# A graph-attention kernel: the adjacency read by GpSimd's converting queue, masks made four blocks at a time

**Profile.** How to read it: one execution, slowest core, us unless ns; L and a number is a source line. 1 busy time by engine, 2 the same in 40 slices (tenths; PEclk the granted TensorE clock), 3 DMA queues, 4 the chain that set the end, 5 groups by cost and what they waited for, 6 DMA issues and landing times.

```text
span 3582.9 us, 87038 instructions
## 1 busy us (share of the span) xinstructions
PE 3272.5 (91%) x36670; PEld 1458.1 (41%) x36670; DVE 3235.1 (90%) x5051; ACT 3172.8 (89%) x3225; POOL 205.4 (6%) x158
## 2 busy tenths in 40 slices
PE   3299999999999998999999999989999999998997
PEld 3033333333333333444444444334444444445776
DVE  5899999999999689899999997998999999978887
ACT  5699989999899878899999999988999999987675
POOL 0000000000000000000000000100000000000333
PEclk9599999999999999999999999999999999999998
DMA  9887878888788311111222222111222111223663
GB/s 316 312 309 275 296 263 283 292 278 294 258 284 287 125 60 60 60 72 72 72 72 72 72 72 72 72 60 60 74 82 72 72 72 72 74 82 140 224 246 94
DMA packets 124231, 548.83 MB, mean 153 GB/s; under 512 B 21440, under 2 KB 25536, under 8 KB 91072
## 3 DMA queue, kind: packets, MB, share of 16 engines
q1 hardware_dynamic: 121776, 541.18, 43.1%
q10 hardware_dynamic: 2064, 2.10, 0.3%
HBM read 474.02 MB, written 69.21 MB: 152 GB/s over the span
## 4 chain that ended last, share of the span: by engine, by line
PE 43%; DVE 18%; ACT 17%; issue 17%; DMA 3%; SPq 1%; POOL 0%; DVEq 0%; ACTq 0%; POOLq 0%
PE banks L1199 17%; ACT prob L609 11%; PE banks L1186 10%; DVE scrap L781 9%; PE banks L1299 7%; ACT banks L598 4%; DVE banks L857 4%; PE banks L1207 3%; DMA ring<-in_adj 3%; PE banks L1174 3%; DVE ring L942 2%; ACT ring L514 1%; PE banks L1122 1%; ACT rows L519 1%; PE banks L1163 1%
## 5 line engine op out<-in xcount | busy, mean ns | idle before, releaser
L781 DVE CUSTOM_DVE_ANT_0 scrap<-ring,t_row 128x1024 int8<-128x1024 int8 x1536 | 1814.6, 1222 | 10.8 <-ACT t_row L615 6.5
L1199 PE MATMUL banks<-prob,h_mem 128*64 128x512 f32 x6144 | 1621.4, 608 | 43.7 <-ACT prob L609 25.3
L1186 PEld LDWEIGHTS banks<-big_diag,ring 128*64 128x64 fp8e4 x24576 | 761.2, 110 | 773.8 <-issue 434.9
L857 DVE SCALAR_TENSOR_TENSOR banks<-rows,nb_col 128x1024 f32<-128x1024 f32 x678 | 873.4, 1292 | 217.4 <-ACT prob L609 146.6
L1186 PE MATMUL banks<-big_diag,ring 128*64 128x128 bf16 x24576 | 974.3, 222 | 91.5 <-DVE banks L857 91.1
L609 ACT ACTIVATE prob<-banks,at_col 128x1024 f32<-128x1024 f32 x858 | 953.8, 1113 | 77.9 <-PE banks L1186 73.4
L598 ACT ACTIVATE banks<-rows,tb_col 128x1024 f32<-128x1024 f32 x858 | 958.5, 1117 | 8.2
L609 ACT ACTIVATE prob<-banks,t_col 128x1024 f32<-128x1024 f32 x678 | 752.1, 1109 | 71.0 <-PE banks L1186 70.5
L1199 PEld LDWEIGHTS banks<-prob,h_mem 128*64 128x64 f32 x6144 | 308.0, 137 | 181.3 <-ACT prob L609 113.9
L1174 PEld LDWEIGHTS banks<-rows_sb,sel 3*128 3x128 bf16 x1716 | 80.6, 91 | 709.8 <-ACT banks L598 580.7
L514 ACT ACTIVATE ring<-ring 128x1024 int8<-128x1024 int32 x292 | 306.5, 1050 | 70.5 <-DMA ring<-in_adj 70.5
(11 more groups left out here) (168 smaller groups left out, 1008.1 us busy)
## 6 DMA issues: line engine op xcount, KB each, us to landing
ring<-in_adj SPq DMA_DIRECT2D x512, 512.0 KB, 4.8
ring<-mask_bytes SPq DMA_DIRECT2D x192, 1024.0 KB, 4.8
mask_bytes<-ring SPq DMA_DIRECT2D x64, 1024.0 KB, 7.7
out_x<-x_cur SPq DMA_DIRECT2D x8, 256.0 KB, 3.7
prob<-in_L_gnn_a SPq DMA_DIRECT2D x6, 0.2 KB, 8.0
prob<-in_L_gnn_W SPq DMA_DIRECT2D x3, 16.0 KB, 8.2
x_cur<-in_x ACTq DMA_DIRECT2D x1, 0.2 KB, 13.2
prob<-in_L_gnn_U SPq DMA_DIRECT2D x1, 16.0 KB, 7.5
```

Source lines behind the costliest of these rows:

```text
L781: dve.tensor_tensor_reduce(scrap[:, no % 2, :], chunk(g)[:, b, :], t_row[:, W * c:W * c + W], 1.0, -3.0e38, ALU.add, ALU.max, part_max[:, ...
L857: dve.scalar_tensor_tensor(out=z(k), in0=rows[:, S % 2, 0, :], scalar=nb_col[:, lp, jb:jb + 1], in1=rows[:, v % 2, 1, :], op0=ALU.max, op1 ...
L1186: last = pe.matmul(into[F * i:F * i + F, P * b:P * b + P], edges8(g)[:, b, at:at + F], big_diag[:, :], start=False, stop=False, skip_group ...
L1199: last = pe.matmul(banks[F * h:F * h + F, 6, :], x_aug[:, jb, :], prob[:, k % PROBS, BANK * h:BANK * h + BANK], start=fresh, stop=False, s ...
```

**Timings so far.**

| what | us |
|---|---|
| median of 3 runs | 3590.21 |
| lowest and highest run | 3587.46, 3591.99 |
| the profiled execution | 3584.8 |
| its span in the trace | 3582.9 |
| TensorE, matmul busy | 3272.5 (91%) |
| VectorE busy | 3235.1 (90%) |
| ScalarE busy | 3172.8 (89%) |
| GpSimd busy | 205.4 (6%) |

**Task.**

```
h = x @ W;  e = leaky_relu((h @ a1)[:, None] + (h @ a2)[None, :])
e = where(adj > 0, e, -big);  p = softmax(e, axis=1)
x = layernorm(x + elu(p @ h))
```

**Modification.** The adjacency's loads move from SyncE's queue to GpSimd's, which converts int32 to int8 on the way, four blocks to a transfer, straight into the ring. The ring has twelve slots instead of ten (eleven later); the four int32 buffers are gone. ScalarE converts nothing. VectorE turns the 0/1 bytes into mask bytes in place, four blocks at a time taken as 1024 int32 words per partition: exclusive-or with 0x01010101, then a shift left by 6, so 0 is an edge and 64 none. It does so two blocks ahead of the first row maximum that reads them. The sign of the mask changes with it (`BIG`, `subtract` in the row maximum, `is_le` and `scale=-1.0` in the aggregation), and a small buffer that lay among the pieces moves to `rows_sb`.

```
-SLOTS0 = 10
-SLOTS = 11
-PIECES = 4
+SLOTS = 12
+HALF = 4
-NO_EDGE = -40
-BIG = 2.0 ** 90
+NO_EDGE = 64
+ONE_EACH = 0x01010101
+NO_EDGE_SHIFT = 6
+BIG = -2.0 ** 95
...
 @ SyncE
-            for n in range(SB * CH):
-                if n >= PIECES:
-                    block_there(sp, n - PIECES)
-                g, b = n // SB, n % SB
-                sp.dma_start(piece(n), adj_pieces[g // NS, g % NS, b, :, :]).then_inc(pieces_in[n % PIECES], 16)
-                if b == PIECES - 1 and g > 0:
-                    store(g - 1)
-            store(CH - 1)
+            for g in range(CH):
+                store(g)
...
 @ GpSimd
+            def load(g):
+                for h in range(2):
+                    if before_of[g] is not None:
+                        pool.wait_ge(mask_done, SB * (before_of[g] + 1))
+                        pool.wait_ge(stored[slot_of[g]], 16 * fills_of[before_of[g]])
+                    blocks = slice(HALF * h, HALF * h + HALF)
+                    pool.dma_start(chunk(g)[:, blocks, :], adj_chunks[g // NS, g % NS, :, blocks, :])\
+                        .then_inc(raw_in[slot_of[g]][h], 16)
+
+            load(0)
...
+            for g in range(1, SLOTS):
+                load(g)
...
+                    to_load = range(SB * S + SLOTS, min(SB * S + SLOTS + SB, CH)) if L == 0 else range(0)
+                    for g in to_load[:2]:
+                        load(g)
...
                     if S > 0:
                         power(S - 1)
+                    for g in to_load[2:]:
+                        load(g)
...
 @ ScalarE
-            for q in range(2 * NS):
-                to_bytes(q)
...
-                to_bytes(2 * NS + q)
-            for n in range(4 * NS, EARLY0):
-                to_bytes(n)
...
-                        if L == 0 and k + EARLY0 < SB * CH and not by_vector(k + EARLY0):
-                            to_bytes(k + EARLY0)
...
 @ VectorE
-                dve.tensor_tensor_reduce(scrap[:, no % 2, :], chunk(g)[:, b, :], t_row[:, W * c:W * c + W], 1.0, -3.0e38,
-                                         ALU.add, ALU.max, part_max[:, S % 2, b, c:c + 1]).then_inc(max_done, 1)
+                dve.tensor_tensor_reduce(scrap[:, no % 2, :], t_row[:, W * c:W * c + W], chunk(g)[:, b, :], 1.0, -3.0e38,
+                                         ALU.subtract, ALU.max, part_max[:, S % 2, b, c:c + 1]).then_inc(max_done, 1)
...
+            def to_bytes(m):
+                g, h = m // 2, m % 2
+                part = slice(HALF * W * h, HALF * W * h + HALF * W)
+                words = chunk(g).rearrange("p b w -> p (b w)")[:, part].bitcast(I32)
+                dve.wait_ge(raw_in[slot_of[g]][h], 16 * fills_of[g])
+                dve.tensor_scalar(words, words, ONE_EACH, NO_EDGE_SHIFT, ALU.bitwise_xor, ALU.logical_shift_left)\
+                   .then_inc(bytes_done, 1)
+
+            def bytes_before(n):
+                if n == 0:
+                    to_bytes(0)
+                if (n + LEAD) % HALF == 0 and n + LEAD < KT:
+                    to_bytes((n + LEAD) // HALF)
```

More of the change, by code:

```diff
@@ L23 @@
 LAYERS = 3
-SLOTS0 = 10
-SLOTS = 11
-PIECES = 4
+SLOTS = 12
+HALF = 4
 PROBS = 3
-EARLY0 = 72
 AHEAD0 = 71
@@ L51, in build @@
     Ws, As = (W0, W1, W2), (a0, a1, a2)
-    free = list(range(SLOTS0))
-    slot_of, before_of, fills_of, held, filled = [], [], [], {}, {}
+    slot_of = [g % SLOTS for g in range(4 * CH)]
+    before_of = [g - SLOTS if g >= SLOTS else None for g in range(4 * CH)]
+    fills_of, filled = [], {}
     for g in range(4 * CH):
[L57 to L66, removed]
+        way = (slot_of[g], g < CH)
+        filled[way] = filled.get(way, 0) + 1
+        fills_of.append(filled[way])
     def by_relu(k):
@@ L78, in build @@
         maxes_to.append((maxes_to[-1] if k else 0) + (not by_relu(k)))
[L81 to L87, removed]
     def two_part(S):
@@ L193, in build @@
         mask_dram = nc.dram_tensor("mask_bytes", [CH, P, SB * W], I8, kind="Internal")
-        adj_pieces = adj.rearrange("(s b p) (c w) -> s c b p w", p=P, b=SB, w=W)
+        adj_chunks = adj.rearrange("(s b p) (c w) -> s c p b w", p=P, b=SB, w=W)
         out_rows = out.rearrange("(s b p) f -> s p b f", p=P, b=SB)
@@ L206, in build @@
         spare = sb("spare", [P, NB * F + PROBS * W + 4 * W - SB * W - 2 * W], F32)
-        ring = sb("ring", [P, (SLOTS0 * SB + 4 * PIECES) * W], I8)
+        ring = sb("ring", [P, SLOTS * SB * W], I8)
         x_cur = sb("x_cur", [P, NB, F], F32)
@@ L247, in build @@
         den_t = e_o[:, :, :].rearrange("p b f -> p (b f)")
-        bytes_end = SLOTS0 * SB * W
         def chunk(g):
@@ L255, in edges8 @@
                 .rearrange("p (b w) -> p b w", b=SB)
[L257 to L262, removed]
+        t_rows = rows_sb[:, 0, :]
         big_tmp = rows[:, :, :, :].rearrange("p i k w -> p (i k w)").rearrange("p (b f) -> p b f", f=F)
@@ L276, in build @@
         low = [32 * h for h in range(2)]
+        t_low = [64, 96]
         parts_by = parts[:, :, 0:3 * PARTS].rearrange("p b (q r) -> p r q b", r=PARTS)
@@ L314, in build @@
         cleared = sem("cleared")
[L315 to L318, removed]
+        raw_in = [[sem(f"raw_in{i}_{h}") for h in range(2)] for i in range(SLOTS)]
+        bytes_done = sem("bytes_done")
+        stored = [sem(f"stored{i}") for i in range(SLOTS)]
         chunk_in = [sem(f"chunk_in{i}") for i in range(SLOTS)]
@@ L363, in block_there @@
         def block_there(engine, n):
[L364 to L367, removed]
+            engine.wait_ge(bytes_done, n // HALF + 1)
         def chunk_there(engine, g):
-            block_there(engine, SB * g + SB - 1)
-            block_there(engine, SB * g + SB - 2)
+            engine.wait_ge(bytes_done, 2 * g + 2)
         LOADS_IN = 16 * (3 * LAYERS + 1)
@@ L388, in store @@
                   .then_inc(stored[slot_of[g]], 16)
-            for n in range(SB * CH):
-                if n >= PIECES:
-                    block_there(sp, n - PIECES)
-                g, b = n // SB, n % SB
-                sp.dma_start(piece(n), adj_pieces[g // NS, g % NS, b, :, :]).then_inc(pieces_in[n % PIECES], 16)
-                if b == PIECES - 1 and g > 0:
-                    store(g - 1)
-            store(CH - 1)
+            for g in range(CH):
+                store(g)
             for g in range(CH, 4 * CH):
                 held_by = before_of[g]
-                if held_by is None:
-                    chunk_there(sp, CH - 1)
-                elif held_by < 3 * CH:
+                if held_by < 3 * CH:
                     sp.wait_ge(mask_done, SB * (held_by + 1))
@@ L506, in _ @@
             act.dma_start(x_cur[:, :, :], x.rearrange("(b p) f -> p b f", p=P)).then_inc(x_in, 16)
[L508 to L515, removed]
             def copy_fill(name, to, width):
@@ L534, in copy_t_row @@
                     act.wait_ge(fill_done, fill_no[("trow", L, c, 0)] + 1)
-                    if c == 0:
-                        chunk_there(act, CH - 1)
-                    for at in low:
+                    for at in t_low:
                         last = act.activation(t_rows[at:at + PARTS, :], misc_b[at:at + PARTS, 0:BANK], ACT.Copy)
@@ L692, in _ @@
                             act.wait_ge(agg_step, SB * (g - 1) + b + 1)
-                        act.activation(adj_f[:, b, :], chunk(at)[:, b, :], ACT.Relu, bias=1.0).then_inc(adj_done_a, 1)
+                        act.activation(adj_f[:, b, :], chunk(at)[:, b, :], ACT.Relu, bias=1.0, scale=-1.0).then_inc(adj_done_a, 1)
                     if jc > 0 and r == 0:
@@ L712, in _ @@
             then(dve.tensor_tensor(sel_col[:, 0:2], sel_col[:, 0:2], sel_col[:, 2:4], ALU.add))
+            for at in t_low:
+                then(dve.tensor_reduce(sel_col[:, 2:3], ident[:, at:at + PARTS], AX_X, ALU.add))
+                then(dve.tensor_tensor(sel_col[:, 0:1], sel_col[:, 0:1], sel_col[:, 2:3], ALU.add))
             dve.tensor_copy(sel[:, :, :], sel_col[:, 0:2].unsqueeze(2).to_broadcast([P, 2, P]))
@@ L806, in prepare @@
                 dve.tensor_scalar(parts[:, :, 2 * PARTS:3 * PARTS], row_max[:, :].unsqueeze(2).to_broadcast([P, SB, PARTS]),
-                                  NO_EDGE / 2, None, ALU.is_lt)
+                                  -NO_EDGE / 2, None, ALU.is_lt)
                 if two_part(S) and not early:
@@ L934, in split @@
                     then(dve.tensor_tensor(x_parts[:, blocks, F:2 * F - 1], xs, high, ALU.subtract))
[L936 to L943, removed]
+            def to_bytes(m):
[10 more added lines that the diff above has]
+                    to_bytes((n + LEAD) // HALF)
             for n in range(AHEAD0):
+                bytes_before(n)
                 row_maximum(n // TS, n % TS)
@@ L960, in _ @@
                             score(k + LEAD)
+                        if L == 0:
+                            bytes_before(k + AHEAD0)
                         for to, n in row_maxima_at(L, s, u):
@@ L964, in _ @@
```

(8 more changed lines are left out.)

**Outcome.** The edit hardly moved the run time (-0.23%).

| | before | after |
|---|---|---|
| median, us | 3589.43 (14 runs) | 3582.28 (14 runs) |
| lowest and highest run, us | 3587.46, 3595.03 | 3577.83, 3583.70 |
| span of the profiled execution, us | 3582.9 | 3580.6 |
| TensorE, VectorE, ScalarE busy, us | 3272.5, 3235.1, 3172.8 | 3273.1, 3183.7, 2921.1 |
| first relu of layer 0's loop, us from the start | 158.7 | 173.6 |

The ratio is 0.9977 (95% interval 0.9969 to 0.9985): 7 us faster, where 22 were forecast. The last three lines split it: the loop became 21.7 us shorter, and it begins 14.9 us later, 6.8 us together. The two spans differ by only 2.3 us, because behind the loop the trace of after took 2225.3 us and that of before 2220.8; in the traces of all eight kernels here this rest lies between these two values, so some 4 us of a single trace's span say nothing about the change. Two things are to be explained, the loop and the start.

A forecast was written before the change was run, and what follows sets the result against it. The prediction took TensorE as the engine with the least left in layer 0; 20 us from its idle time plus about 2 before 270 us gave 3590 - 22, about 3568 us, 8 times in 10 between 3546 and 3625.

The forecast's parts named there:

- The loop: Layer 0, 270 to 1170 us: TensorE goes from 94.5% to 96.7% busy, 900 us become about 880, so 20 us less.
- the 2 us that the forecast added for the stretch before 270 us: Layer 0's loop before 270 us: the change adds about 2 us of gain to the 20.
- One pass on four blocks: VectorE's conversion in layer 0: 0.7 to 1.1 us for four blocks, 0.17 to 0.28 us a block against 0.34.
- The start hardly moves: Before layer 0's loop: the first score, at 158.68 us before the change, hardly moves.
- whatever the transfers do: Start: VectorE's 71 row maxima from about 52 us, 1.22 + 0.08 us each, plus 18 conversions of 0.7, last until about 157.
- a converting queue that is too slow: Layer 0: converting packets take 1.5 times as long, transfer share passes 1.1, time about 3720 us; slower was given 0.28.

**Why the prediction was right about the loop and wrong about the start.**

**The loop: right, in size too.** The prediction took TensorE as the engine with the least left in layer 0, read its idle time there, and took from the stretch after the last conversion that it would go from 94.5% to 96.7% busy: 22 us. It went to 96.8%, and layer 0's loop became 21.7 us shorter (1203.4 to 1181.7 us); over the whole loop TensorE's idle time fell from 57.7 to 37.2 us. That the size fits so closely is partly luck. In the stretch from which the 96.7% was borrowed VectorE was busy 79% of the time (142.68 of 180 us), in the changed kernel 90% (811.55 of 900). And the 2 us that the forecast added for the stretch before 270 us rest on no row: before the change TensorE was busy there without a gap from 180 to 270 us (columns as in the earlier trace rows: the window, its length, then TensorE's busy us):

```profile
180.00:270.00 90.00, 90.00 (x1074) 32.23 (x1074) 88.43 (x128) 87.93 (x86) 0.00 (x0) 1.00 0.90 310
```

The prediction named ScalarE's and VectorE's relief together and left open which of them counted. It is VectorE's. With VectorE's time put back alone, spaced as before the change, the loop took 1201.8 us and the kernel 3602.28, 20.0 us over the changed kernel; with ScalarE's time put back alone, 844.80 us busy in 900, the loop took 1185.0 us and the kernel 3582.45, the changed kernel's time. The mechanism is the wait of the mask's matmuls for VectorE's scores: 37.3 us before, 17.5 after, 37.1 with VectorE's time back, 18.6 with ScalarE's back (in the 900 us from 270 to 1170). So the 252 us that ScalarE lost over the whole kernel (3172.8 to 2921.1) bought 3 us of the loop at most once VectorE was relieved, and the 51 us that VectorE lost (3235.1 to 3183.7) bought 20. One thing stays open: put back on top of more VectorE time than before the change, ScalarE's time did cost 14 us of the loop.

**One pass on four blocks: right.** The prediction gave VectorE's pass that turns the bytes of four blocks into mask bytes 0.7 to 1.1 us; it took 686 ns, the lower end.

**"The start hardly moves": wrong, and this is the step that failed.** The prediction let VectorE start its row maxima at about 52 us, as before, and need until about 157 us "whatever the transfers do". The length came out: VectorE's first row maximum stood at 71.35 us and the first relu at 173.6, 102 us later, against the forecast's 105. Its terms did so partly by luck: the row maxima follow each other every 1.15 us and not every 1.30, and VectorE waited 7.6 us for TensorE, which the sum leaves out. The beginning of this stretch was wrong. It hangs on `entity_embs`, and that is itself a transfer. Before, the adjacency was queued behind it and it landed 15.4 us after its issue; in the changed kernel it came in beside 24 prefetching transfers, whose packets took 72.9% of the transfer engines' time in the first 50 us, and took 36.4 us. Held back until `entity_embs` and `x` had landed, the same prefetch let the loop begin at 152.2 instead of 173.6 us and the kernel take 3557.47 us instead of 3582.28. That is the main cause why the change brought 7 us and not 22: 21.7 gained in the loop, 14.9 given back at the start. With that mended, the loop begins 6.5 us earlier than before the change (152.2 against 158.7 us), where the chain of work had run through the adjacency's pieces, and the whole change brings 32 us. So the start could move both ways. What should have been asked of the change at the start is what else is in the air when the twelve slots are filled at once.

The Trainium skill, DMA: Bandwidth & Descriptors, § Queues, rings and completion order, says that a transfer engine goes round the queues that have work, one packet each. The trace agrees: from 9 to 22 us the three queues moved 928, 931 and 877 of the packets that the profile counts, from 24 to 44 us the two that still had work 1595 and 1535. So the small transfers slow down and don't wait for the end of the large ones. (Whether a packet of the profile is what the page calls one is not shown.)

**The rival, a converting queue that is too slow: it did not happen.** The prediction feared that its packets might take 1.5 times as long and bring the transfer engines' share past 1.1. When it works alone the queue writes about 106 GB/s, which is 424 GB/s read, and the share in the loop fell from 0.81 to 0.76. VectorE never waited for a transfer in the loop. The Trainium skill, SBUF — State Buffer, names VectorE's hold on a port shared with GpSimd as a way for such a queue to starve; with VectorE 90% busy the loop's adjacency transfers landed after 10.4 us in the median and none was waited for, so if it happens here it costs nothing that shows. Whether VectorE's instructions here hold that port is not shown.

**The range** reached from 3546 to 3625 us and held 3582; the size of the change was three times too large.

**What to carry to other kernels.**

When a prefetch moves to a queue of its own, it no longer stands behind the small transfers with which it shared one: list what else is in flight at that moment, and make the bulk wait for what starts the chain of work. When two engines are relieved at once, look at which of them the bound engine waits for; the other's relief may be worth nothing, and an equal amount of work put back on each alone tells them apart. Work put back for such a test must cost the engine what the old work cost it, and the trace has to be read for that: two passes in a row, the second waiting for the first, took 1.33 us of VectorE where two spaced ones took 1.20, and the loop grew by 35 us instead of 20.

**What was not expected of the hardware.**

The converting transfer from int32 to int8 was no slower than the plain one: 106 GB/s written, or four times that read, where SyncE's queue moved a mean of 351 GB/s, stores included, and 441 in its highest slice, from 45 to 90 us before the change. These are the GB/s of all queues in the run in which the small inputs went first, 45 to 90 us in 40 slices; in those at 103 to 109 the converting queue is alone, the higher ones hold stores of the mask as well:

```profile
GB/s 105 109 105 105 105 108 105 106 103 77 96 338 275 321 148 107 105 104 107 106 105 105 106 108 105 103 109 106 193 314 330 279 107 104 107 106 105 161 315 295
```

And VectorE's exclusive-or with a shift on 1024 int32 words per partition, in place, took 686 ns, no longer than the multiply and add of one block from int32 to int8 (689 ns), so taking four bytes as one word cut the cost per converted block to a quarter.
